# Norms with tokens along partitions and row sums accumulated by ScalarE's squares

## The chip, the cores and the metric

The program runs on one core of one Trainium2 chip. The metric is the device time of one execution in microseconds; lower is better. The engines are TensorE (PE, its weight loads PEld), VectorE (DVE), ScalarE (ACT), GpSimd (POOL) and SyncE (SP), which here only issues DMAs.

## What is computed

A stack of four blocks over 4096 tokens of 128 features: a latent attention block (MLA), six layers of local attention and feed-forward (L0), a block with a convolution, a gated recurrence and a feed-forward (gru), and two more local layers (L1). Each block is followed by a layer norm over the features of `x + block(x)`; inside each local layer stands one more norm, and inside gru three root-mean-square norms:

```python
def _layernorm(x, axis=-1, eps=1e-05):
    m = jnp.mean(x, axis=axis, keepdims=True)
    v = jnp.var(x, axis=axis, keepdims=True)
    return (x - m) / jnp.sqrt(v + eps)

# in each local layer, on tokens of which half the features are shifted by one token
mu = x.mean(-1, keepdims=True)
var = ((x - mu) ** 2).mean(-1, keepdims=True)
xn = (x - mu) / jnp.sqrt(var + 1e-05) * g + bln

def _rmsnorm(x, gamma):
    n = jnp.sqrt(jnp.sum(x * x, axis=-1, keepdims=True))
    return x / jnp.maximum(n, 1e-12) * math.sqrt(x.shape[-1]) * (gamma + 1.0)
```

## The kernel before

The activations lie in SBUF as 128 features on partitions by 4096 tokens along the free axis (`xa`, `xb`, `xres`, and the normalised `hn`). The program is a sequence of phases. Each is a block with one program for each engine, and a barrier of all engines ends it. Semaphores inside a phase order the engines.

`Norm.phase` is one such phase. It goes over 8 chunks of 512 tokens, two at a time (`pairs`). With the features on partitions, a mean over features is a sum over partitions, so TensorE makes it:

- L165: for a layer norm, centring. Each term is a product with a centring matrix (`center`, or `center_a` and `center_b` for the unshifted and the shifted half); the terms add up in a PSUM bank, `cen(n)`. An rms norm has no such step and reads its source from SBUF.
- L196: ScalarE squares the 512 columns.
- L173: a product with `mean` (every entry 1/128) puts the variance of each token on all 128 partitions, `var(n)`.
- L225 (rms only): VectorE floors it. L204 and L210: ScalarE takes Ln, and Exp of minus one half of it, a first guess of the inverse root.
- L234, L242, L247: VectorE does a Newton step in three operations. L253: it multiplies the centred values with the result.
- L185 or L188: ScalarE writes the chunk, with gain and bias (`gain`) or plain.
- L261: if there is an `out2`, GpSimd copies the chunk there.

All of these work on 128x512 elements. On ScalarE the order is written out by hand: squares of a pair, the writes of the pair before, both Ln, both Exp. VectorE goes through the steps pair by pair. Over the program the phase is executed 15 times: one inner norm in each of the six L0 and two L1 layers (`gain`, `bias`, out to `hn`), four outer norms (`out2=m.xres`), and three rms norms. In two of the outer norms SP loads weights and tables of the next block (`sp_work`).

Of the kernel before, what the change touches and what calls it, by code (L numbers as in the profile page):

```python
# [8 lines left out]
ALU = mybir.AluOpType  # L9
# [38 lines left out]
class Machine:  # L48


    def __init__(self, nc, ctx):
# [12 lines left out]
        self.mean = sb("mean", [P, P])  # L64
# [33 lines left out]
class Norm:  # L98


    def __init__(self, m):
        self.m = m
        self.sq, at = m.carve(0, [P, 2, HALF])
        self.lnv, at = m.carve(at, [P, 2, HALF])
        self.y0, at = m.carve(at, [P, 2, HALF])
        self.t1, at = m.carve(at, [P, 2, HALF])
        self.t2, at = m.carve(at, [P, 2, HALF])
        self.t3, at = m.carve(at, [P, 2, HALF])
        self.un, at = m.carve(at, [P, 2, HALF])
        self.fl, at = m.carve(at, [P, 2, HALF])  # L110
        self.s_cen = m.sem("norm_centred")
        self.s_sq = m.sem("norm_squared")
        self.s_var = m.sem("norm_variance")
        self.s_floor = m.sem("norm_floored")
# [5 lines left out]
        self.s_un = m.sem("norm_scaled")  # L120
        self.s_out = m.sem("norm_written")

    def phase(self, kind, terms=None, src=None, gain=None, bias=None, out=None, out_at=0, out2=None, sp_work=None):
# [5 lines left out]
        nc, m, s = self.m.nc, self.m, self  # L129
        layer = kind == "layer"  # L130

        ln_scale = 2.0 ** 24
        floor = 1e-24 / P
        eps = NORM_EPS if layer else 0.0
        CH = TOK // HALF
        pairs = [(n, n + 1) for n in range(0, CH, 2)]

        def cen(n):
            return m.psum[:, n % 4, :]

        def var(n):
            return m.psum[:, 4 + n % 4, :]

        def chunk(buf, n, at=X0):
            return buf[:, at + n * HALF:at + (n + 1) * HALF]

        with nc.Block() as block:  # L147
            if sp_work:
                block.sync(sp_work)

            @block.tensor
            def _(pe):
                pe.sem_inc(s.s_cen, LEAD)
                pe.sem_inc(s.s_var, LEAD)
                for pair in pairs:
                    for n in pair:
                        if not layer:
                            break

                        pe.wait_ge(s.s_un, after(n - 4))  # L160
                        for i, (mat, buf, shifted) in enumerate(terms):

                            cut = 1 if shifted and n % 2 == 0 else 0
                            at = X0 + n * HALF + cut - shifted
                            mm = nc.tensor.matmul(cen(n)[:, cut:HALF], mat[:, :], buf[:, at:at + HALF - cut], start=i == 0, stop=True,  # L165
                                                  skip_group_check=True)
                        mm.then_inc(s.s_cen, 1)
                    for n in pair:

                        pe.wait_ge(s.s_sq, after(n))  # L170

                        pe.wait_ge(s.s_t1, after(n - 4))
                        nc.tensor.matmul(var(n), m.mean[:, :], s.sq[:, n % 2, :], start=True, stop=True, skip_group_check=True).then_inc(s.s_var, 1)  # L173

            @block.scalar
            def _(act):
                act.preload_act_table_set("natural_log_exp_and_others")
                for x in (s.s_sq, s.s_ln, s.s_y0, s.s_out):
                    act.sem_inc(x, LEAD)

                def finish(n):

                    act.wait_ge(s.s_un, after(n))
                    if gain is not None:
                        nc.scalar.activation(chunk(out, n, out_at), s.un[:, n % 2, :], ACT.Identity, scale=gain,  # L185
                                             bias=bias if bias is not None else 0.0).then_inc(s.s_out, 1)
                    else:
                        nc.scalar.activation(chunk(out, n, out_at), s.un[:, n % 2, :], ACT.Copy).then_inc(s.s_out, 1)  # L188

                for pair in pairs:  # L190
                    for n in pair:

                        act.wait_ge(s.s_var, after(n - 2))
                        if layer:
                            act.wait_ge(s.s_cen, after(n))
                        nc.scalar.activation(s.sq[:, n % 2, :], cen(n) if layer else chunk(src, n), ACT.Square).then_inc(s.s_sq, 1)  # L196
                    for n in pair:
                        if n >= 2:
                            finish(n - 2)
                    for n in pair:  # L200

                        act.wait_ge(s.s_var if layer else s.s_floor, after(n))
                        act.wait_ge(s.s_y0, after(n - 2))
                        nc.scalar.activation(s.lnv[:, n % 2, :], var(n) if layer else s.fl[:, n % 2, :], ACT.Ln, scale=ln_scale,  # L204
                                             bias=eps * ln_scale).then_inc(s.s_ln, 1)
                    for n in pair:
                        act.wait_ge(s.s_ln, after(n))

# [2037 lines left out]
```

## Time and profile before

| | us |
|---|---|
| median of 3 runs | 6055.45 |
| lowest and highest | 6046.13, 6065.56 |
| the profiled execution | 6047.62 |
| its span, first to last instruction | 6045.8 |

| engine | busy us | share of the span |
|---|---|---|
| TensorE | 5180.8 | 86% |
| VectorE | 3982.2 | 66% |
| ScalarE | 3674.3 | 61% |
| GpSimd | 3081.5 | 51% |

The shares are averages over phases with different limits. A phase is read from the time line, which lists the instructions in order of their start; instructions of one kind that follow each other are merged into a row with their count.

### The profile page before, as it was taken

The page shows a single profiled execution, that of the slowest core. Times are in us where ns is not written, and L with a number is a line of the kernel's source. Part 1 is how long each engine was busy: PE and PEld are TensorE (multiplying, and loading weights), DVE is VectorE, ACT ScalarE, POOL GpSimd, SP SyncE. Part 2 cuts the span into 40 slices and gives each one's busy share as a digit, 9 for nine tenths or more (in the row PEclk, how much of TensorE's full clock was granted, in tenths as well). Part 3 has the DMA queues.
Part 4 walks back from the last instruction along what each step waited for, and adds up shares of the span by engine and source line. Part 5 has one row for each costly group of instructions (what it writes and reads, how often), then busy time and mean ns, then how long its engine had stood idle before and what let it go on. Part 6 is the DMA issues. An engine that isn't in the chain of part 4 may idle for free. (4 is left out here: it accounts for less than half of the span.)

```text
span 6045.8 us, 196293 instructions
## 1 busy us (share of the span) xinstructions
PE 5180.8 (86%) x77434; PEld 3176.5 (53%) x77434; DVE 3982.2 (66%) x5953; ACT 3674.3 (61%) x8150; POOL 3081.5 (51%) x3879
## 2 busy tenths in 40 slices
PE   3888799988998899889988998899974678888887
PEld 1333266646664566456654666466631236645653
DVE  2777577746774677557755776477644558856884
ACT  2666577736774577557764776477632336644663
POOL 0000188817882688458844886388700026624660
PEclk7899899989998999999989999899996789999999
DMA  2100011101110111111110111111100000000000
GB/s 89 29 24 23 31 38 38 38 22 37 38 38 28 31 38 38 34 26 39 38 36 23 38 38 29 30 38 38 34 17 4 0 24 0 0 7 4 0 0 21
DMA packets 151849, 166.12 MB, mean 27 GB/s; under 512 B 47167, under 2 KB 116828, under 8 KB 149468
## 3 DMA queue, kind: packets, MB, share of 16 engines
q1 hardware_dynamic: 151004, 154.43, 9.5%
q8 instruction: 582, 9.54, 0.7%
q14 instruction: 263, 2.15, 0.1%
HBM read 45.07 MB, written 8.39 MB: 9 GB/s over the span
## 5 line engine op out<-in xcount | busy, mean ns | idle before, releaser
L1216 POOL TENSOR_TENSOR arena<-arena 128x1024 f32<-128x1024 f32 x384 | 906.2, 2360 | 618.3 <-DVE arena L1150 367.5
L1134 ACT ACTIVATE arena<-psum 64x256 f32<-64x256 f32 x1536 | 581.8, 379 | 401.5 <-PE psum L1052 388.2
L974 PE MATMUL psum<-arena 128*128 128x512 f32 x1536 | 747.1, 610 | 82.3 <-ACT arena L1079 58.1
L1222 POOL TENSOR_TENSOR arena<-arena,att_rinv 128x1024 f32<-128x1024 f32 x384 | 731.5, 1905 | 30.1
L1165 DVE TENSOR_REDUCE att_mx<-psum 128x8 f32<-128x512 f32 x384 | 265.5, 691 | 646.9 <-PE psum L1015 646.9
L261 POOL COPY xres<-xa 128x512 f32<-128x512 f32 x32 | 19.4, 616 | 1160.4 <-ACT xa L188 1160.4
L314 PE MATMUL psum<-hn,ffn_w 128*114 (+3 forms) x972 | 454.3, 619 | 118.5 <-ACT L332 118.5
L1146 DVE TENSOR_TENSOR arena<-psum,arena 128x1024 f32<-128x1024 f32 x384 | 465.9, 1213 | 99.6 <-ACT arena L1085 99.6
L1150 DVE TENSOR_TENSOR arena<-psum,arena 128x512 f32<-128x512 f32 x768 | 489.9, 678 | 0.0
L1052 PEld LDWEIGHTS psum<-arena 64*64 64x64 f32 x24576 | 398.6, 136 | 157.0 <-issue 156.9
L1061 PE MATMUL psum<-arena 128*128 128x128 f32 x3072 | 458.5, 294 | 19.9 <-ACT arena L1134 19.9
L1681 DVE TENSOR_REDUCE arena<-psum 128x1 f32<-128x512 f32 (+3 forms) x768 | 380.1, 551 | 133.0 <-PE psum L1584 107.6
L1158 DVE TENSOR_REDUCE att_ssq<-arena 128x16 f32<-128x1024 f32 x384 | 463.1, 1206 | 0.0
L1052 PE MATMUL psum<-arena 64*64 64x32 f32 x24576 | 440.7, 221 | 10.3 <-issue 8.4
L985 PE MATMUL psum<-ident,arena 128*128 128x128 f32 x3072 | 421.9, 281 | 25.6 <-POOL arena L1222 25.2
L1227 POOL TENSOR_TENSOR arena<-arena,att_rden 128x512 f32<-128x512 f32 x384 | 401.0, 1044 | 48.7 <-DVE att_rden L1179 48.7
L974 PEld LDWEIGHTS psum<-arena 128*128 128x128 f32 x1536 | 269.0, 196 | 288.9 <-issue 225.6
L1034 PE MATMUL psum<-arena 128*64 128x256 f32 x3072 | 418.1, 393 | 0.0
L1657 ACT ACTIVATE arena<-psum 128x512 f32<-128x512 f32 (+3 forms) x768 | 322.9, 493 | 152.8 <-PE psum L1635 92.7
L1061 PEld LDWEIGHTS psum<-arena 128*128 128x128 f32 x3072 | 383.8, 196 | 55.6 <-ACT arena L1134 21.3
L1085 ACT ACTIVATE arena<-psum 128x1024 f32<-128x1024 f32 x384 | 386.8, 1007 | 14.7 <-PE psum L974 14.6
L1117 ACT ACTIVATE arena<-psum 128x512 f32<-128x512 f32 x384 | 230.5, 600 | 261.8 <-PE psum L1024 260.2
(217 smaller groups left out, 11397.2 us busy)
## 6 DMA issues: line engine op xcount, KB each, us to landing
arena<-arena SPq DMA_DIRECT2D x768, 64.0 KB, 2.0
arena<-arena SPq DMA_DIRECT2D x1536, 32.0 KB, 2.1
arena<-parts SPq DMA_DIRECT2D x384, 32.0 KB
arena<-in_L_wqkv SPq DMA_DIRECT2D x7, 1536.0 KB, 6.6
parts<-arena SPq DMA_DIRECT2D x16, 384.0 KB, 2.9
arena<-in_L_wo SPq DMA_DIRECT2D x7, 512.0 KB, 7.2
arena<-in_rope_L SPq DMA_DIRECT2D x2, 1408.0 KB, 6.1
ffn_w<-in_L_w SPq DMA_DIRECT2D x8, 341.0 KB
```

What stands on the lines that cost most here:

```text
L314: nc.tensor.matmul(bank[0:HC[c], c, :], s.w1[:, off[which] + HO[c]:off[which] + HO[c] + HC[c]], m.hn[:, at], start=True, stop=True, skip_g ...
L974: mm = nc.tensor.matmul(ps[:, side, :], s.h[:, tile % NT, :], att.wqkv[:, at:at + GW], start=True, stop=True, skip_group_check=True)
L985: mm = nc.tensor.transpose(bank[:, c * P:(c + 1) * P], s.qkr[:, n % 2, side, c * P:(c + 1) * P], m.ident[:, :])
L1034: mm = nc.tensor.matmul(ps[HD * p:HD * (p + 1), 2, b * GW // 2:(b + 1) * GW // 2], s.h[:, tile % NT, HD * b:HD * (b + 1)], att.wqkv[:, at: ...
L1052: mm = nc.tensor.matmul(ps[out, 5 + p, at:at + 32], v, s.et[rows, c, 32 * b:32 * (b + 1)], start=True, stop=True, skip_group_check=True)
L1061: mm = nc.tensor.matmul(p_wo, att.wo[:, 4 * split(n)[1] + c, :], s.ot[:, c, :], start=c == 0, stop=True, skip_group_check=True)
L1134: ins = nc.scalar.activation(dst, src, ACT.Copy)
L1146: nc.vector.tensor_tensor(s.cos[:, :, :].rearrange("p a (h d) -> p a h d", d=HD), src, tabs[:, :, 0, :].unsqueeze(2).to_broadcast([P, 2, G ...
L1150: ins = nc.vector.tensor_tensor(to[:, :, :, a * H2:(a + 1) * H2], src[:, :, :, (1 - a) * H2:(2 - a) * H2], tabs[:, :, 1, a * H2:(a + 1) * ...
L1158: nc.vector.reduce_sum(s.ssq[:, :], s.sq[:, :].rearrange("p (h d) -> p h d", d=HD), AX_X).then_inc(s.s_squares_summed, 1)
L1216: nc.gpsimd.tensor_tensor(flat(s.qkr[:, n % 2, :, :]), flat(s.cos[:, :, :]), flat(s.sin[:, :, :]), ALU.add).then_inc(s.s_rotated, 1)
L1222: nc.gpsimd.tensor_tensor(qk, qk, s.rinv[:, :].unsqueeze(2).to_broadcast([P, 2 * GH, HD]), ALU.mult).then_inc(s.s_normalised, 1)
```

## The change

The norm works on tokens along partitions. For each tile of 128 tokens TensorE takes the tokens as the stationary operand and the centring matrix as the moving one, so that the centred tile comes out with tokens on partitions (`pe_turn`); for an rms norm it transposes the tile. ScalarE squares each tile of 128 columns with `accum_out`, which gives the sum over the features of each token: four operations, and four sums, for a chunk. The product with `mean` is gone, and with it the matrix and its load. Ln, Exp, the floor and the Newton step work on these 128x4 sums. VectorE multiplies the chunk with the result, broadcast along the features; TensorE transposes the four tiles back (`pe_back`), and ScalarE writes the chunk from PSUM. The factor 1/128 moves into constants.

For shifted tokens the first tile of a sequence reads from `edge`, four tiles that GpSimd fills at the start of the phase. The copy to `out2` is a DMA on SP's queue, after `sp_work`. The chunks are no longer taken in pairs: each engine has its steps in an order with up to three chunks under way. The initial increments of the semaphores (LEAD) are replaced by waits that are left out for chunks that don't exist.

```diff
+        def pe_turn(pe, n):
+            done(pe, s.s_un, n - 4)
+            for i in range(PER):
+                tile = PER * n + i
+                seq, at = tile // TILES, X0 + tile * P
+                to = turned(n)[:, i * P:(i + 1) * P]
+                if not layer:
+                    mm = nc.tensor.transpose(to, src[:, at:at + P], m.ident[:, :])
+                    continue
+                for k, (mat, buf, shifted) in enumerate(terms):
+                    tokens = buf[:, at - shifted:at - shifted + P]
+                    if shifted and seq and tile % TILES == 0:
+                        pe.wait_ge(s.s_edge, SEQS)
+                        tokens = s.edge[:, seq, :]
+                    mm = nc.tensor.matmul(to, tokens, mat[:, :], start=k == 0, stop=True, skip_group_check=True)
+            mm.then_inc(s.s_turned, 1)
+
+        def pe_back(pe, n):
+            done(pe, s.s_un, n)
+
+            done(pe, s.s_out, n - 4)
+            for i in range(PER):
+                mm = nc.tensor.transpose(back(n)[:, i * P:(i + 1) * P], s.un[:, n % 2, i * P:(i + 1) * P], m.ident[:, :])
+            mm.then_inc(s.s_back, 1)
+
+        def act_square(act, n):
+            done(act, s.s_turned, n)
...
+            for i in range(PER):
+                cols = slice(i * P, (i + 1) * P)
+                ins = nc.scalar.activation(s.sq[:, n % 2, cols], turned(n)[:, cols], ACT.Square, accum_out=s.ssq[:, n % 2, i:i + 1])
+            ins.then_inc(s.s_sq, 1)
+
+        def act_guess(act, n):
+            done(act, s.s_sq if layer else s.s_floored, n)
+
+            done(act, s.s_y0, n - 2)
+            nc.scalar.activation(s.lnv[:, n % 2, :], (s.ssq if layer else s.floored)[:, n % 2, :], ACT.Ln, scale=scale,
+                                 bias=eps * scale).then_inc(s.s_ln, 1)
...
+        def dve_scale(dve, n):
+            done(dve, s.s_t3, n)
+
+            done(dve, s.s_back, n - 2)
+            nc.vector.tensor_tensor(heads(s.un[:, n % 2, :]), heads(turned(n)), s.t3[:, n % 2, :].unsqueeze(2).to_broadcast([P, PER, P]),
+                                    ALU.mult).then_inc(s.s_un, 1)
...
+                    if sp_work:
+                        sp_work(sp)
+                    if out2 is not None:
+                        for n in range(CH):
+                            done(sp, s.s_out, n)
+                            sp.dma_start(chunk(out2, n, out_at), chunk(out, n, out_at)).then_inc(s.s_copied, 16)
+                        sp.wait_ge(s.s_copied, 16 * CH)
 
             @block.tensor
             def _(pe):
...
+                for n in range(-3, CH):
+                    step(pe_turn, pe, n + 3)
+                    step(pe_back, pe, n)
 
             @block.scalar
             def _(act):
                 act.preload_act_table_set("natural_log_exp_and_others")
...
+                for n in range(-2, CH + 1):
+                    step(act_guess, act, n + 1)
+                    step(act_square, act, n + 2)
+                    step(act_write, act, n - 1)
 
             @block.vector
             def _(dve):
...
+                for n in range(-1, CH):
+                    step(dve_newton, dve, n)
+                    step(dve_floor, dve, n + 1)
+                    step(dve_scale, dve, n)
+
+            if edges:
                 @block.gpsimd
                 def _(pool):
...
+                    buf = [buf for _, buf, shifted in terms if shifted][0]
+                    nc.gpsimd.memset(s.edge[:, :, 0:1], 0.0).then_inc(s.s_edge, 1)
+                    for seq in range(1, SEQS):
+                        at = X0 + seq * SEQ
+                        nc.gpsimd.tensor_copy(s.edge[:, seq, 1:P], buf[:, at:at + P - 1]).then_inc(s.s_edge, 1)
```

## Rows read from the trace of the kernel before

**Rows 1.** The page: the span, and engines with busy us and share.

```profile
span 6045.8 us, 196293 instructions
PE 5180.8 (86%) x77434; PEld 3176.5 (53%) x77434; DVE 3982.2 (66%) x5953; ACT 3674.3 (61%) x8150; POOL 3081.5 (51%) x3879
```

**Rows 2.** Time line of an inner norm: start us, us, engine, line, operation, count, idle before.

```profile
1250.44 2.07 PE L165 MATMUL psum<-xb,center_a 128*128 128x512 f32 x2 [2.21 <-DVEq L218]
...
1263.09 1.52 ACT L185 ACTIVATE hn<-arena,ffn_vec 128x512 f32<-128x512 f32 x2 [1.39 <-DVE arena L253]
...
1266.12 1.29 DVE L234 SCALAR_TENSOR_TENSOR arena<-psum,arena 128x512 f32<-128x512 f32 x2 [2.47 <-ACT arena L210]
...
1269.73 1.28 DVE L253 TENSOR_TENSOR arena<-psum,arena 128x512 f32<-128x512 f32 x2
1270.45 1.52 ACT L185 ACTIVATE hn<-arena,ffn_vec 128x512 f32<-128x512 f32 x2 [2.87 <-DVE arena L253]
...
1285.17 1.52 ACT L185 ACTIVATE hn<-arena,ffn_vec 128x512 f32<-128x512 f32 x2 [3.84 <-DVE arena L253]
```

**Rows 3.** Groups by line: count, then busy us, mean ns, idle before.

```profile
L234 DVE SCALAR_TENSOR_TENSOR arena<-psum,arena 128x512 f32<-128x512 f32 x120 | 77.3, 686 | 240.7 <-ACT arena L210 240.7
...
L253 DVE TENSOR_TENSOR arena<-psum,arena 128x512 f32<-128x512 f32 x96 | 61.4, 679 | 0.0
```

**Rows 4.** Time line of an outer norm: its start and end.

```profile
692.65 1.13 PE L165 MATMUL psum<-xres,center 128*128 128x512 f32 x2 [3.12 <-DVEq L218]
...
727.35 1.22 POOL L261 COPY xres<-xa 128x512 f32<-128x512 f32 x2 [5.86 <-ACT xa L188]
```

**Rows 5.** Time line of an rms norm: start, two writes a pair apart, end.

```profile
4542.32 1.28 ACT L177 ACT_TABLE_LOAD   x1 [17.88 <-PEq L95]
4543.62 1.15 ACT L196 ACTIVATE arena<-xa 128x512 f32<-128x512 f32 x2
...
4569.82 1.33 ACT L185 ACTIVATE hn<-arena 128x512 f32<-128x512 f32 x2 [7.08 <-DVE arena L253]
...
4581.35 1.33 ACT L185 ACTIVATE hn<-arena 128x512 f32<-128x512 f32 x2 [7.08 <-DVE arena L253]
...
4588.61 1.34 ACT L185 ACTIVATE hn<-arena 128x512 f32<-128x512 f32 x2 [3.84 <-DVE arena L253]
```

**Rows 6.** Time line of TensorE: 128x128 f32 passes at half and at full clock.

```profile
1246.44 1.80 PE L1061 MATMUL psum<-arena 128*128 128x128 f32 x8 [1.66 <-ACT arena L1134]
...
4990.15 1.05 PE L577 MATMUL psum<-arena 128*128 128x128 f32 x8
4991.04 1.04 PE L556 MATMUL psum<-ident,arena 128*128 128x128 f32 x8
```

**Rows 7.** Busy time in stretches; PEclk is granted TensorE clock, 1.00 being full.

```profile
1250.00:1254.00 4.00, 3.56 (x5) 1.70 (x6) 0.00 (x0) 1.26 (x1) 0.00 (x0) 0.55 0.00 0
1254.00:1258.00 4.00, 4.00 (x10) 1.60 (x10) 0.00 (x0) 2.18 (x4) 0.00 (x0) 1.00 0.00 0
...
4559.00:4590.00 31.00, 7.56 (x8) 2.35 (x8) 17.45 (x28) 12.93 (x24) 0.00 (x0) 0.56 0.00 0
```

**Rows 8.** ScalarE: a 128x128 group by line, and small operations on the time line.

```profile
L1657 ACT ACTIVATE arena<-psum 128x128 f32<-128x128 f32 x128 | 29.4, 277 | 39.1 <-PE psum L1635 38.8
...
5605.98 0.21 ACT L603 ACTIVATE att_lnv<-att_ssq 128x16 f32<-128x16 f32 x1
5606.22 0.22 ACT L607 ACTIVATE att_y<-att_lnv 128x16 f32<-128x16 f32 x1
5606.34 0.58 ACT L614 ACTIVATE arena<-psum 128x512 f32<-128x512 f32 x1
```

**Rows 9.** VectorE: a small operation, by line.

```profile
L1179 DVE RECIPROCAL att_rden<-att_den 128x8 f32<-128x8 f32 x384 | 78.0, 203 | 13.2
```

**Rows 10.** DMA issues on the page: count, KB each, us to landing.

```profile
arena<-arena SPq DMA_DIRECT2D x768, 64.0 KB, 2.0
...
parts<-arena SPq DMA_DIRECT2D x16, 384.0 KB, 2.9
```

More of the change, by code:

```diff
@@ L120, in __init__ @@
         self.s_un = m.sem("norm_scaled")
+        self.s_back = m.sem("norm_turned_back")
         self.s_out = m.sem("norm_written")
+        self.s_copied = m.sem("norm_copied")
     def phase(self, kind, terms=None, src=None, gain=None, bias=None, out=None, out_at=0, out2=None, sp_work=None):
         nc, m, s = self.m.nc, self.m, self
+        CH, PER = self.CH, self.PER
         layer = kind == "layer"
-        ln_scale = 2.0 ** 24
-        floor = 1e-24 / P
-        eps = NORM_EPS if layer else 0.0
@@ L135, in phase, with turned, back, heads @@
-        CH = TOK // HALF
-        pairs = [(n, n + 1) for n in range(0, CH, 2)]
-        def cen(n):
+        edges = layer and any(shifted for _, _, shifted in terms)
+        scale = 2.0 ** 17
+        eps = P * NORM_EPS if layer else 0.0
+        floor = 1e-24
+        def turned(n):
             return m.psum[:, n % 4, :]
-        def var(n):
+        def back(n):
             return m.psum[:, 4 + n % 4, :]
+        def heads(ap):
+            return ap.rearrange("p (t d) -> p t d", t=PER)
@@ new lines, in act_write, with dve_floor @@
+        def act_write(act, n):
+            done(act, s.s_back, n)
+            if gain is not None:
+                nc.scalar.activation(chunk(out, n, out_at), back(n), ACT.Identity, scale=gain,
+                                     bias=bias if bias is not None else 0.0).then_inc(s.s_out, 1)
+            else:
+                nc.scalar.activation(chunk(out, n, out_at), back(n), ACT.Copy).then_inc(s.s_out, 1)
+        def dve_floor(dve, n):
+            done(dve, s.s_sq, n)
+            done(dve, s.s_ln, n - 2)
+            if not layer:
+                nc.vector.tensor_scalar(s.floored[:, n % 2, :], s.ssq[:, n % 2, :], floor, None, ALU.max).then_inc(s.s_floored, 1)
@@ new lines, in dve_scale, with step, _ @@
+        def dve_scale(dve, n):
[3 more added lines that the diff above has]
+                                    ALU.mult).then_inc(s.s_un, 1)
+        def step(part, eng, n):
+            if 0 <= n < CH:
+                part(eng, n)
+        with nc.Block() as block:
+            if sp_work or out2 is not None:
+                @block.sync
+                def _(sp):
+                    if sp_work:
[5 more added lines that the diff above has]
+                        sp.wait_ge(s.s_copied, 16 * CH)
@@ L151, in _ @@
             @block.tensor
             def _(pe):
[L153 to L173, printed above, removed]
+                for n in range(-3, CH):
+                    step(pe_turn, pe, n + 3)
+                    step(pe_back, pe, n)
@@ L177, in _ @@
                 act.preload_act_table_set("natural_log_exp_and_others")
[L178 to L207, printed above, removed]
-                        act.wait_ge(s.s_t3, after(n - 2))
-                        nc.scalar.activation(s.y0[:, n % 2, :], s.lnv[:, n % 2, :], ACT.Exp, scale=-0.5,
-                                             bias=12 * float(np.log(2.0))).then_inc(s.s_y0, 1)
@@ L256, in phase @@
-            if out2 is not None:
+                for n in range(-1, CH):
[3 more added lines that the diff above has]
+            if edges:
                 @block.gpsimd
                 def _(pool):
-                    for n in range(CH):
-                        pool.wait_ge(s.s_out, after(n))
-                        nc.gpsimd.tensor_copy(chunk(out2, n, out_at), chunk(out, n, out_at))
+                    buf = [buf for _, buf, shifted in terms if shifted][0]
[3 more added lines that the diff above has]
+                        nc.gpsimd.tensor_copy(s.edge[:, seq, 1:P], buf[:, at:at + P - 1]).then_inc(s.s_edge, 1)
```

87 lines of the change are left out of this document (37 added, 50 removed).

## The prediction, made before the changed kernel ran

> **What bounds the kernel now.** I began with the page: TensorE is busy for 86% of the span, but it is a mean over many stages [rows 1], so it says nothing of the norms. The time line shows them as stages that stand alone: a barrier, a table load, the norm, a barrier. The code runs 15: 8 inner ones (six in the L0 loop, two in L1), 4 outer ones (with the second copy `out2`) and 3 of kind "rms"; all three engines wait for one another in them. In an inner one the first matmul starts at 1250.44 and the last write ends at 1286.69 (1285.17 + 1.52): 36.25 us for 8 chunks. Pair follows pair every 7.36 us, from the write at 1263.09 to the one at 1270.45, so 3.68 us a chunk [rows 2]. What fills the period: VectorE's add at 1266.12 to the multiply's end is 1269.73 + 1.28 = 1271.01, 4.89 us of four full-width operations for each of two chunks; then, through ScalarE's write, Ln and Exp, the next pair starts. VectorE waits each time for the Exp (L210): 240.7 us in all [rows 3]. So the stage is bound by a ring of VectorE and ScalarE, one pair at a time, and TensorE has slack. An outer phase takes 692.65 to 728.57 (727.35 + 1.22), 35.92 us, its last 0.7 us GpSimd's copy [rows 4]. An rms phase takes 4543.62 to 4589.95, 46.33 us, 11.53 a pair [rows 5]: its floor operations are queued on VectorE between the Newton steps, so the ring is longer. Together: 8 x 36.25 + 4 x 35.92 + 3 x 46.33 = 573 us, 9.5% of the span. They are all the change can shorten.
>
> **What goes.** The product with the mean matrix (L173), and the full-width Ln, Exp and three Newton operations: the sum of squares becomes one number for each token, so these work on 128x4 elements in place of 128x512. (The matrix product is what made the sums here; no VectorE row sum stands in this kernel before.) The pairs go too: each engine now has an order with up to three chunks in flight.
>
> **What comes on TensorE.** A 128x128x128 f32 product is two passes. At full clock 8 passes of L577 start at 4990.15 and the next group at 4991.04: 0.89 us [rows 6]. A turn in a layer norm is 4 tiles x 2 terms = 16 passes, 1.78 us, and the turn back 8 passes, 0.89: 2.67 us a chunk. In an rms norm both are transposes, 1.78 together. At half clock 8 passes took 1.80 us with a last one of about 0.42, so 0.197 apart [rows 6], and the first turn, which is cold, takes 16 x 0.197 + 0.4 = about 3.6 us to its end. The clock starts an inner norm at 0.55 and is at 1.00 from 1254 on [rows 7]; TensorE will be as dense as it is there.
>
> **What comes on ScalarE.** A small operation that waits for the one before starts 0.24 us after it (L603 to L607), and one that doesn't 0.12 (L607 to L614) [rows 8]. So Ln and Exp cost 0.36. A 128x128 operation from PSUM lasts 0.277 [rows 8]. What the row sum adds is in no row: I take the sum to be read out by a step of its own. Low end: four squares that overlap like independent ones (0.277 less the 0.10 by which L607 overlaps its successor is about 0.17) plus 0.12, 0.29 each. High end: the square in full, and a dependent small operation after it that hides nothing, 0.277 + 0.24 = 0.52. I take 0.40, the square in full and then 0.12, because the read can't begin before the square is done but what follows needs nothing of it. A gain from it is excluded: nothing is taken from the square. Four make 1.60. The write is 1.52 - 0.80 = 0.72 in an inner norm [rows 2], about 0.60 in the others. ScalarE then has 0.36 + 1.60 + 0.72 = 2.68, with waits 2.70 us a chunk (inner), 2.56 (outer), 2.58 (rms).
>
> **VectorE** has three dependent small operations, each 0.203 us as in L1179 [rows 9], plus some 0.05 of signalling, and one full-width multiply of 0.68 [rows 3]: 1.45 us, hidden by both others. The turn back of chunk n stands three turns behind the turn of n, 8 us at this period; square, guess, Newton and multiply need some 6 after the turn began, so no ring closes. The floor of an rms chunk is issued while ScalarE writes (0.6 us), and is hidden; if that cover were gone it would cost some 0.3 a chunk, 7 us in all. GpSimd's three edge copies (128x127 each, under the 0.61 of a 128x512 one, half of 1.22 [rows 4]) have the first two chunks' turns, over 5 us, to finish in.
>
> **The phases.** Inner: 3.6 to the first square, 8 x 2.70, and at the end the drain: after the last Exp come 0.75 Newton, 0.73 multiply, 1.15 turn back = 2.6, of which two earlier writes fill 1.4, so 1.2. That is 26.4 us against 36.25: 9.85 saved, x8 = 79. Outer: TensorE's way gives 1.7 lost to the cold clock + 8 x 1.78 + 4 x 0.89 = 19.5 to the last turn, then square 1.8, write 0.6, guess 0.4, Newton and multiply 1.5, turn back 1.15, write 0.63 = 25.6. The copy of xres is now on SP's queue, behind the loads of `sp_work` and before the phase's end; 64 KB land in 2.0 us and 384 KB in 2.9 [rows 10], so 256 KB in about 2.5, of which only the last chunk's stands on the path: 28.1 against 35.92, 7.8 saved, x4 = 31. Where a load of the next family waits first, the copies still have some ten microseconds of the phase to catch up. rms: the table load at 4542.32 gives the start; TensorE starts about then and half-clock transposes end near 4544.7, 1.1 after the old first square; 1.1 + 8 x 2.58 + 1.3 = 23.0 against 46.33: 23.3 saved, x3 = 70. Sum 180 us. The profiled execution took 6047.6 (span 6045.8), 7.8 less than the median of the runs: 6055.4 - 180 = **5875 us**. TensorE's idle at the end of a norm shrinks to the last write and the barrier; if that keeps the clock up, the cold start of the next stage goes too, which by the 4 us at 0.55 [rows 7] costs about 1.8 us: at most 15 x 1.8 = 27 us. I count nothing for it but let the low end take it in.
>
> **The rivals.** *The row sums are cheap* (0.29 each): then TensorE bounds the layer norms; inner 25.8 (10.45 x 8 = 84), outer 31, rms 1.1 + 8 x 2.14 + 1.3 = 19.5 (26.8 x 3 = 80): 195, **5860**. For it: squares are independent. Against it: one accumulator is shared. *They are dear* (0.52): inner 3.6 + 8 x 3.18 + 1.2 = 30.2 (6.0 x 8 = 48), outer 32 (3.9 x 4 = 16), rms 26.9 (19.4 x 3 = 58): 122, **5933**. ScalarE becomes the bound everywhere. *Transposes don't raise the clock*: an rms norm now has nothing else on TensorE, and the clock there was low before, 0.56 at a busy share of a quarter [rows 7]. At half clock its passes take 2 x 1.78 = 3.56 a chunk, 8 x 3.56 + 1 = 29.5 a phase in place of 23.0: 18 us less gain, near **5893**. That transposes don't engage the full clock is what the Trainium skill says (TensorE: Matmul & The Clock Gate, Part 4: PE-mode transpose); the f32 transposes of L556, eight in 1.04 us, ran at full speed right behind matmuls [rows 6], so the trace does not decide it. *Slower*: the clock stays at 1.2 GHz in all norms. A layer chunk takes 3 x 1.78 = 5.34 us on TensorE, 44.3 a phase with the ends, 46.8 outer: 8 x 8.0 + 4 x 10.9 = 108 lost against 3 x 16.8 = 50 won, near **6113**. It decides from 36.25 - 5 = 31 us for 8 chunks, 3.9 each, that is a mean clock under about 0.7. Against it: before, the clock reached 1.00 after some four microseconds in the same stage [rows 7], with similar work. *It doesn't shorten them*, each engine's order stalling on a wait not seen: as ScalarE needs 3.9 a chunk for this, 0.7 us for each square, over twice its own row.
>
> **How the numbers follow.** Forecast (some 5862 to 5905) 0.50; cheap sums, or clock kept up afterwards (below 5862) 0.17; dear sums 0.19; transposes at half clock 0.09; no gain 0.02; slower 0.03. The range 5840 to 5945 takes in both ends of the row sum and the clock on either side. 0.3% (18 us) is about what a measurement of this kernel can tell from no change: faster 0.95, same 0.02, slower 0.03.
>
> **What would show it.** In an inner phase: the period of writes at 2.7 us a chunk, ScalarE nearly without idle, four squares in 1.6 us; the phase 26 us long; the rms phase 23, with the granted clock at 1.00 after its start; SP's last copy landing some 2.5 us after the last write. Wrong would be: squares with their sums far from 0.4 us, TensorE at 5 us a chunk, SP's copies late behind the loads, or VectorE's small operations much above 0.25.

## The result and the profile after

The changed kernel takes 5821.9 us (5818.8 to 5825.5), the kernel before 6059.8 in the same comparison: a ratio of 0.961, 95% interval 0.959 to 0.963, 238 us less. The forecast was 5875, in 5840 to 5945. The direction and the mechanism held, but the gain was 58 us larger than forecast and the time lies below the range. The profiled execution took 5824.5 us, with this span and these engines on its page (they answer to [rows 1]):

```profile
span 5822.7 us, 199926 instructions
PE 5135.2 (88%) x78922; PEld 3319.9 (57%) x78922; DVE 3815.1 (66%) x5953; ACT 3653.2 (63%) x8990; POOL 3069.1 (53%) x3879
```

The profiled spans differ by 223 us. I summed the 15 norms in the two traces, each from its first to its last instruction, signalling included: 587.7 us before, 349.2 after, 238.5 less, which is the whole difference of the medians. The other 15 us lie in the L0 stages between norms, which the change doesn't touch: between the second and the seventh norm they take 2940 us in the trace before, 2958 in the one after, and from 2940 to 2962 in the twelve traces below, where their code is the same again. They vary from execution to execution; no cost of the change is seen there. So from here on I compare the sums of the norms. They vary too, by when the granted clock rises in an inner norm: of the eight in this trace, six last 24.4 to 24.6 us at a mean clock of 0.85, and two 23.3 and 22.9 at 0.92 and 0.94. In pool_copy below, whose edit leaves inner norms alone, four of the eight are short ones, and their sum is 2.6 us smaller for that alone. A few us in a sum show nothing, then; small effects are read from norms at like clock.

The time line of an inner norm after, answering to [rows 2] (first turn, the writes, the drain):

```profile
1241.38 0.77 PE L176 MATMUL psum<-center_a,xb 128*128 128x128 f32 x2 [1.80 <-PEq L94]
...
1252.22 0.80 ACT L213 ACTIVATE hn<-psum,ffn_vec 128x512 f32<-128x512 f32 x1
...
1253.42 0.28 ACT L196 ACTIVATE arena<-psum 128x128 f32<-128x128 f32 x1
...
1253.60 0.19 ACT L196 ACTIVATION_READ_ACCUMULATOR arena<-psum 128x1 f32 x1
...
1253.69 0.27 ACT L196 ACTIVATE arena<-psum 128x128 f32<-128x128 f32 x1
...
1254.44 0.80 ACT L213 ACTIVATE hn<-psum,ffn_vec 128x512 f32<-128x512 f32 x1
...
1255.10 0.23 ACT L203 ACTIVATE arena<-arena 128x4 f32<-128x4 f32 x1
...
1255.36 0.21 ACT L208 ACTIVATE arena<-arena 128x4 f32<-128x4 f32 x1
1255.45 0.60 PE L184 MATMUL psum<-ident,arena 128*128 128x128 f32 x4
...
1264.76 0.78 ACT L213 ACTIVATE hn<-psum,ffn_vec 128x512 f32<-128x512 f32 x1 [1.19 <-PE psum L184]
```

The norm lasts from 1241.38 to 1265.54, 24.16 us where [rows 2] had 36.25. A chunk is written every 2.22 us in place of 3.68. Two things differ from the forecast. The turn back (L184) is four passes, `x4`, not eight. And a square with its sum takes 0.25 to 0.27 us, from the square at 1253.42 to the next at 1253.69: the read-out is an instruction of its own, as I supposed, 0.2 us long, but it starts 0.1 us before the square's end, and the next square starts 0.1 us before the read's. The four squares and the four reads end in the write 1.02 us after the first square.

The chain of work that ended last, in order of time, shows what sets the period of the last norm, an outer one (start, length in us, what):

```profile
5800.87 1.79 PE psum L176 x16
5802.66 0.44 PE psum L184 x4
5803.09 1.79 PE psum L176 x16
```

The chain runs through TensorE: 16 passes of a turn in 1.79 us, and the next turn 2.22 after it. The rest is the four passes of the turn back. ScalarE is busy too. These are the groups by line, and the busy times in two stretches, of an inner norm and of an rms norm (the same columns as [rows 3] and [rows 7]):

```profile
L196 ACT ACTIVATE arena<-psum 128x128 f32<-128x128 f32 x480 | 126.3, 277 | 41.8 <-PE psum L176 39.3
L196 ACT ACTIVATION_READ_ACCUMULATOR arena<-psum 128x1 f32 x480 | 99.3, 207 | 0.0
L242 DVE TENSOR_TENSOR arena<-psum,arena 128x512 f32<-128x512 f32 x120 | 83.0, 692 | 63.8 <-ACT arena L196 63.3
```

```profile
1253.00:1261.00 8.00, 7.93 (x72) 7.69 (x70) 4.10 (x16) 7.55 (x43) 0.00 (x0) 1.00 0.00 1
...
4464.00:4472.00 8.00, 4.82 (x33) 3.87 (x32) 5.07 (x21) 7.87 (x46) 0.00 (x0) 0.93 0.01 2
```

In the inner norm TensorE is busy for 7.93 of 8 us. In the rms norm ScalarE is, for 7.87. The rms norm's time line, answering to [rows 5]:

```profile
4457.07 1.28 ACT L270 ACT_TABLE_LOAD   x1 [19.56 <-PEq L94]
4457.10 3.64 PE L169 MATMUL psum<-ident,xa 128*128 128x128 f32 x16 [11.48 <-PEq L94]
4458.36 0.28 ACT L196 ACTIVATE arena<-psum 128x128 f32<-128x128 f32 x1
...
4468.60 0.70 ACT L213 ACTIVATE hn<-psum,arena 128x512 f32<-128x512 f32 x1
...
4470.60 0.71 ACT L213 ACTIVATE hn<-psum,arena 128x512 f32<-128x512 f32 x1
...
4476.15 0.69 ACT L213 ACTIVATE hn<-psum,arena 128x512 f32<-128x512 f32 x1 [0.74 <-PE psum L184]
```

From the first square to the last write it takes 18.48 us, where [rows 5] gave 46.33, with 2.0 us a chunk. The first square waits for nothing but the table load, as in the kernel before, where the forecast had it 1.1 us later behind the transposes: four tiles are four passes, and at half clock 16 of them took 3.64 us.

The first outer norm (695.35 to the last write's end at 716.28) takes 20.93 us. ScalarE then stands idle for 4.21 us until the next stage, where it was 2.11 before, because SP's last copy must land:

```profile
715.68 0.60 ACT L216 ACTIVATE xa<-psum 128x512 f32<-128x512 f32 x1 [0.81 <-PE psum L184]
...
720.49 0.31 ACT L2179 ACTIVATE att_mask<-hn 128x128 bf16<-128x128 f32 x1 [4.21 <-PEq L94]
```

The page has these copies at 2.3 us from issue to landing:

```profile
xres<-xa SPq DMA_DIRECT2D x32, 256.0 KB, 2.3
```

### The profile page after: what moved, and what is told of

It is laid out like the page before. It is cut to its first block and busy times, and to the rows that moved or that the text cites. A ratio compares the mean times of both kernels' runs of the same rounds, so it can differ in the third digit from the quotient of the medians.

```text
span 5822.7 us, 199926 instructions
## 1 busy us (share of the span) xinstructions
PE 5135.2 (88%) x78922; PEld 3319.9 (57%) x78922; DVE 3815.1 (66%) x5953; ACT 3653.2 (63%) x8990; POOL 3069.1 (53%) x3879
## 3 DMA queue, kind: packets, MB, share of 16 engines
q14 instruction: 271, 2.22, 0.1%
## 5 line engine op out<-in xcount | busy, mean ns | idle before, releaser
L494 POOL TENSOR_TENSOR arena<-arena,att_scale_qk 128x352 f32<-128x352 f32 x80 | 71.2, 927 | 1232.9 <-PEq L2176 596.3
L1014 PE MATMUL psum<-ident,arena 128*128 128x128 f32 x3072 | 421.7, 280 | 22.7 <-POOL arena L1251 22.7
L1114 ACT ACTIVATE arena<-psum 128x1024 f32<-128x1024 f32 x384 | 386.9, 1008 | 16.6 <-PE psum L1003 15.8
```

Source lines behind the costliest of these rows:

```text
L1014: mm = nc.tensor.transpose(bank[:, c * P:(c + 1) * P], s.qkr[:, n % 2, side, c * P:(c + 1) * P], m.ident[:, :])
```

## The experiments

Each is the changed kernel with the edit shown, named by its label. "Norms" is the sum over the 15 norms in the profiled execution, "period" the distance of two writes in the middle of an inner norm, and the ratio is against the kernel before.

| kernel | median us | ratio, 95% interval | norms us | period us |
|---|---|---|---|---|
| before | 6059.8 | | 587.7 | 3.68 |
| changed | 5821.9 | 0.961 (0.959 to 0.963) | 349.2 | 2.22 |
| back_two | 5852.4 | 0.966 (0.964 to 0.967) | 374.0 | 2.68 |
| squares_dear | 5827.0 | 0.962 (0.960 to 0.964) | 364.5 | 2.36 |
| both_dear | 5851.2 | 0.965 (0.963 to 0.967) | 386.9 | 2.68 |
| no_sums | 5799.4 | 0.957 (0.956 to 0.959) | 332.4 | 2.22 |
| one_term | 5783.8 | 0.956 (0.955 to 0.958) | 312.5 | 2.08 |
| rebuilt | 5901.3 | 0.975 (0.973 to 0.976) | 439.7 | 2.87 |
| shallow | 6081.7 | 1.005 (1.003 to 1.006) | 615.0 | near 6 |
| shallow_free | 5896.4 | 0.975 (0.973 to 0.976) | 431.8 | 2.7 |
| free | 5818.5 | 0.962 (0.960 to 0.963) | 349.7 | 2.22 |
| vector_sums | 5811.4 | 0.960 (0.958 to 0.961) | 347.0 | 2.22 |
| pool_copy | 5817.5 | 0.961 (0.959 to 0.962) | 344.3 | 2.22 |
| best | 5797.9 | 0.958 (0.957 to 0.960) | 337.1 | 2.22 |

### Two passes for the turn back

```diff
-                mm = nc.tensor.transpose(back(n)[:, i * P:(i + 1) * P], s.un[:, n % 2, i * P:(i + 1) * P], m.ident[:, :])
+                mm = nc.tensor.matmul(back(n)[:, i * P:(i + 1) * P], s.un[:, n % 2, i * P:(i + 1) * P], m.ident[:, :], start=True, stop=True, skip_group_check=True)
```

> The changed kernel, but the four tiles of a chunk are turned back by an ordinary f32 product with the identity (two passes each) in place of a transpose (one pass). Theory A (a chunk of a layer norm takes as long as TensorE's passes, 20 x 0.111 = 2.22 us, with ScalarE's 2.14 right behind): 24 passes make 2.66 us, so 8 x 0.44 = 3.5 us for each of 12 layer norms and about 0.5 at the end of each of 15, some +50 us against the changed kernel (5822), near 5870; the three rms norms grow by their ends only. Theory B (my forecast's periods were right and the surplus of the gain came from outside them: fill, drain, later stages): the period is already near 2.7 and nothing but the ends moves, +7 us.

The period went to 2.68 us, as 24 passes of 0.111 us need (2.66):

```profile
1264.34 0.80 ACT L213 ACTIVATE hn<-psum,ffn_vec 128x512 f32<-128x512 f32 x1
1267.02 0.80 ACT L213 ACTIVATE hn<-psum,ffn_vec 128x512 f32<-128x512 f32 x1
```

The norms grew by 25 us, half of what I expected. An inner norm grew by 1.95 on average, and by some 2.3 where the clock rises late in both (26.7 to 26.9 against 24.4 to 24.6), not 4.0. I had let all eight turns back count, but only four of them stand ahead of the last turn, 4 x 0.44 = 1.8, and the very last one adds its 0.44 at the end; the others fall where TensorE has gaps. My forecast's own sum had that right (4 x 0.89). The rms norms stayed (20.1 each). Theory B is out: the period was not near 2.7 in the changed kernel.

### Dearer squares, and both

```diff
+                nc.scalar.activation(s.extra[:, i, :], turned(n)[:, i * PER:(i + 1) * PER], ACT.Copy)
                 ins = nc.scalar.activation(s.sq[:, n % 2, cols], turned(n)[:, cols], ACT.Square, accum_out=s.ssq[:, n % 2, i:i + 1])
```

> The changed kernel with one more small copy (128x4, from PSUM) on ScalarE ahead of each square, which brings a square with its sum from the 0.25 us of the trace to about 0.35 to 0.37. Theory A: ScalarE needs 2.14 + 0.4 to 0.5 = 2.5 to 2.6 us a chunk and becomes the bound of the layer norms: +0.3 to 0.4 a chunk, 96 chunks, and +0.4 to 0.5 for 24 rms chunks, so +40 to +50 us. Theory C (TensorE bounds the layer norms with room to spare): only the rms norms grow, +11 us.

> Both edits together: two passes for each tile turned back, and the extra small copy ahead of each square. Theory A (the period is the larger of the two engines' needs): 2.66 against 2.5 to 2.6, so little over the two-pass kernel in the layer norms, and the rms norms as in the kernel with dear squares: +55 to +65 us against the changed kernel, near 5882, which is about the forecast of 5875 rebuilt from its two mis-sized terms. If the needs added up instead, it would be +90 to +100.

An extra 128x4 operation costs ScalarE only 0.05 us, not the 0.10 to 0.12 that I gave it:

```profile
1254.34 0.17 ACT L199 ACTIVATE arena<-psum 128x4 f32<-128x4 f32 x1
...
1254.39 0.29 ACT L203 ACTIVATE arena<-psum 128x128 f32<-128x128 f32 x1
...
1254.55 0.22 ACT L203 ACTIVATION_READ_ACCUMULATOR arena<-psum 128x1 f32 x1
...
1254.64 0.19 ACT L199 ACTIVATE arena<-psum 128x4 f32<-128x4 f32 x1
```

So the square was 0.30, and the period rose by 0.14, to 2.36. ScalarE's need rose by 0.27 a chunk (the rms norms, which ScalarE bounds, went from 1.99 to 2.26): 0.2 by the four copies, the rest around Ln and Exp. The edit was little over half as strong as meant, and the median moved by less than the runs can tell; the norms by 15 us, an rms norm by 2.2. Theory C, that only the rms norms would grow, is against the periods. With both edits the period is 2.68, the same as with the two-pass turn back alone: the larger need rules, the needs don't add. But the sums of the norms do rise by 38 us, near 25 + 15: what the maximum hides in the period shows again in the rms norms and in fill and drain.

### No sums, and one term

The first leaves `accum_out` away and sets the sums to a constant, so its norms don't normalise; the second leaves out the second term of each layer norm's turn.

```diff
-                ins = nc.scalar.activation(s.sq[:, n % 2, cols], turned(n)[:, cols], ACT.Square, accum_out=s.ssq[:, n % 2, i:i + 1])
+                ins = nc.scalar.activation(s.sq[:, n % 2, cols], turned(n)[:, cols], ACT.Square)
```

> The changed kernel without the row sums: the squares don't accumulate, the sums are set to a constant once in each norm, so the norms don't normalise. It takes away the four accumulator reads of a chunk. Theory A: ScalarE falls to about 1.8 us a chunk, but TensorE keeps the 96 layer chunks at 2.22, so they stay; the 24 rms chunks, which ScalarE bounds, go from 1.99 to about 1.65: -8 us, and 0.3 less in each fill or end (-5): about -10 to -13 us. Theory D (ScalarE alone bounds all norms): -0.33 x 120 = -40 us.

```diff
-                for k, (mat, buf, shifted) in enumerate(terms):
+                for k, (mat, buf, shifted) in enumerate(terms[:1]):
```

> The changed kernel with one term in place of two in the turn of every layer norm (the shifted half, or the block's result, is left out, so the output is another one). TensorE needs 12 passes a chunk, 1.33 us in place of 2.22; ScalarE's 2.14 is now the bound. Theory A: the period falls by 0.08 to 0.1 only, 12 x 8 x 0.1 = -10 us, and the first turn, cold, is 1.7 us shorter, of which the table load hides some: 12 x 1.5 = -18: about -28 us, near 5795. If TensorE alone bounded the layer norms, 96 x 0.89 = -85 us.

These find the two bounds. Without the read-outs four squares stand in 0.64 us where it was 1.02 (so a sum costs 0.09 us), yet the period stays at 2.22 to the hundredth:

```profile
1249.95 0.79 ACT L197 ACTIVATE arena<-psum 128x128 f32<-128x128 f32 x4 [0.53 <-PE psum L177]
1250.59 0.80 ACT L216 ACTIVATE hn<-psum,ffn_vec 128x512 f32<-128x512 f32 x1
...
1252.82 0.80 ACT L216 ACTIVATE hn<-psum,ffn_vec 128x512 f32<-128x512 f32 x1
```

In the rms norms, which ScalarE bounds, the chunk falls from 1.99 to 1.63 us, four times 0.09, and each norm by 3.1 us. In all no_sums gained 17 us of the norms where I expected 10 to 13; part of the surplus is the clock, which rose early in five of its eight inner norms.

With 12 passes in place of 20, TensorE's need falls by 0.89 us, and the period by 0.14 only:

```profile
1249.64 0.80 ACT L213 ACTIVATE hn<-psum,ffn_vec 128x512 f32<-128x512 f32 x1
1251.72 0.80 ACT L213 ACTIVATE hn<-psum,ffn_vec 128x512 f32<-128x512 f32 x1
```

So a layer chunk is TensorE's 2.22, and ScalarE's 2.08 stands 6% behind. one_term saved 37 us in the norms, not 28: 3.3 in an inner norm, of which 8 x 0.14 = 1.1 is the period and the rest lies mostly in the shorter cold turns of the start: the first write comes 7.8 us after the norm's start, where it was 10.9.

### The forecast's two terms put back

```diff
-                    mm = nc.tensor.transpose(to, src[:, at:at + P], m.ident[:, :])
+                    mm = nc.tensor.matmul(to, src[:, at:at + P], m.ident[:, :], start=True, stop=True, skip_group_check=True)
...
+                for j in range(3):
+                    x = nc.scalar.activation(s.extra[:, i, j, :], turned(n)[:, (3 * i + j) * PER:(3 * i + j + 1) * PER], ACT.Copy)
                 ins = nc.scalar.activation(s.sq[:, n % 2, cols], turned(n)[:, cols], ACT.Square, accum_out=s.ssq[:, n % 2, i:i + 1])
```

(and the turn back in two passes, as above)

> My forecast's two terms put into the changed kernel: every tile is transposed by an f32 product with the identity (two passes, in the rms norms' first turn too), and three small copies (128x4) stand ahead of each square, at the 0.05 us that one cost in the kernel with dear squares, so that a square with its sum takes 0.40 in place of 0.25 us. If these two terms are the whole error, the 15 norms take together what the forecast gave them, about 58 us more than in the changed kernel, with a chunk of an inner norm near 2.7 to 2.75 us: near 5880. If something else of the gain was missed, the run stays below 5865; if the two terms were too small in the copy too, it is above 5890.

The norms rose by 90 us, not 58, and the run is at 5901, above the 5890 that I named as a limit. The two terms are more than large enough to carry the error of the forecast, and it had a smaller error of the other sign. The time line shows it, with a square at 0.41 us and a period of 2.87 where the forecast had 2.70:

```profile
1265.74 0.92 ACT L219 ACTIVATE hn<-psum,ffn_vec 128x512 f32<-128x512 f32 x1
...
1266.41 0.35 ACT L209 ACTIVATE arena<-arena 128x4 f32<-128x4 f32 x1
...
1266.79 0.20 ACT L214 ACTIVATE arena<-arena 128x4 f32<-128x4 f32 x1
...
1266.95 0.30 ACT L200 ACTIVATE arena<-psum 128x4 f32<-128x4 f32 x3
...
1268.62 0.92 ACT L219 ACTIVATE hn<-psum,ffn_vec 128x512 f32<-128x512 f32 x1
```

From the Ln (1266.41) to the next work (1266.95) pass 0.54 us, where I took 0.36: when operations queue closely behind a long one, the Ln itself lasts longer (0.35, not 0.22) and the Exp waits for its end. The rms norms grew by 8.2 each, of which 8 x 0.79 = 6.3 by the chunk, from 1.99 to 2.78: the squares' 0.15 x 4 = 0.60 and 0.19 around Ln and Exp. The other 1.9 lie in start and drain, where their two-pass turns stand too; I did not part them further.

### The order

```diff
-                for n in range(-3, CH):
-                    step(pe_turn, pe, n + 3)
+                for n in range(-1, CH):
+                    step(pe_turn, pe, n + 1)
...
-                for n in range(-2, CH + 1):
+                for n in range(-1, CH):
+                    step(act_square, act, n + 1)
                     step(act_guess, act, n + 1)
-                    step(act_square, act, n + 2)
-                    step(act_write, act, n - 1)
+                    step(act_write, act, n)
```

> The changed kernel's operations in a shallow order: TensorE turns chunk n+1 and then turns chunk n back, ScalarE squares, guesses, writes; one chunk of lead where the changed kernel has three. Theory A with a ring: from a turned chunk to its turn back lie square 1.0, guess 0.6, Newton 0.6, multiply 0.7 and signals 0.2, 3.1 us, against one period and one turn; 3.1 - P + 2.22 = P gives P = 2.66 in a layer norm, +0.44 a chunk or +3 us each, x12 = 37, and in an rms norm ScalarE's 1.0 + 0.25 + 0.5 + 0.6 = 2.35 against 1.99, +8 for three: +40 to +45 us, near 5865. If the small operations alone made the gain and the order nothing, it stays within 10 us of 5822.

This run lost the whole gain and more: 6082 us, 0.5% slower than before, with the same operations. Its time line:

```profile
1264.90 0.86 PE L184 MATMUL psum<-ident,arena 128*128 128x128 f32 x4 [1.96 <-DVE arena L242]
...
1268.55 0.43 PE L176 MATMUL psum<-center_b,xb 128*128 128x128 f32 x2
1269.01 0.28 ACT L196 ACTIVATE arena<-psum 128x128 f32<-128x128 f32 x1 [2.43 <-PE psum L176]
...
1270.19 0.69 DVE L242 TENSOR_TENSOR arena<-psum,arena 128x512 f32<-128x512 f32 x1 [4.88 <-ACT arena L196]
...
1270.93 0.66 PE L184 MATMUL psum<-ident,arena 128*128 128x128 f32 x4 [1.96 <-DVE arena L242]
1271.43 0.39 PE L176 MATMUL psum<-center_a,xb 128*128 128x128 f32 x2
```

VectorE's multiply of a chunk stood idle for 4.88 us and then started when ScalarE's squares of the *next* chunk were done. The ring that I had drawn has no such wait. It is in the code: `dve_floor(n + 1)` stands ahead of `dve_scale(n)`, and waits for `s_sq` of chunk n+1 in layer norms too, where it has no operation. In the shallow order that ties the turn n+1 to the turn back of n. The granted clock fell as well: the turn passes stand 0.43 apart for a pair from 1265.56 to 1268.55, half speed, after TensorE's gap of 1.96 us ahead of 1264.90. An equal gap ahead of 1270.93 was followed by passes at full speed first (a pair in 0.22 at 1271.43) and by half speed from 1272.15 on. So I took the wait away (it guards only the floor's own operands):

```diff
-            done(dve, s.s_sq, n)
-
-            done(dve, s.s_ln, n - 2)
             if not layer:
+                done(dve, s.s_sq, n)
+                done(dve, s.s_ln, n - 2)
```

> The shallow order again, without one wait: the floor step of VectorE, which has no work in a layer norm, still waits there for the squares of the chunk after, and stands ahead of the multiply. In the shallow order that closes a ring (turn n+1, squares n+1, multiply n, turn back n, turn n+2), near 4.4 us at full clock and up to 6.5 at half: 5.8 was seen. If that wait made the loss, a layer chunk falls to 2.7 to 3.2 us and the run to 5865 to 5900. If the shallow order is slow by itself (the clock falls in TensorE's gaps whatever waits), it stays above 6000.

> The changed kernel in its own order without the same wait. There the multiply of a chunk waits for the squares of the next (63 us of VectorE's idle time in all), but its result is wanted only about two chunks later: theory A expects nothing, within 5 us of the changed kernel in time and within 2 us in the sum of the 15 norms. If the multiply were on the ring, some 0.3 us a chunk would go, -30 us.

In the shallow order the wait was worth 183 us of the norms (615.0 to 431.8). Its writes now stand 2.22 and 3.25 us apart by turns, 2.7 in the mean, as my ring gave for the first run:

```profile
1258.37 0.76 ACT L213 ACTIVATE hn<-psum,ffn_vec 128x512 f32<-128x512 f32 x1
1261.62 0.76 ACT L213 ACTIVATE hn<-psum,ffn_vec 128x512 f32<-128x512 f32 x1
1263.84 0.76 ACT L213 ACTIVATE hn<-psum,ffn_vec 128x512 f32<-128x512 f32 x1
```

In the changed kernel's own order the same edit does nothing (349.7 against 349.2), though the group L242 above shows 63.8 us of idle time before the multiply: with three chunks of lead nobody waits for its result. Against `free`, the shallow order without the wait costs 82 us of the norms; about a third of the 238 us gained. Of the 82, 45 lie in the twelve layer norms and 37 in the three rms norms, where the edit changes nothing: the floor there is an operation, and ahead of the multiply it still waits for the squares of the next chunk.

```profile
4502.20 0.17 DVE L223 TENSOR_SCALAR arena<-arena 128x4 f32<-128x4 f32 x1 [2.77 <-ACT arena L196]
4502.28 0.69 DVE L241 TENSOR_TENSOR arena<-psum,arena 128x512 f32<-128x512 f32 x1
```

Their chunk takes 4.01 us in `shallow` and in `shallow_free` alike, at a granted clock of 0.50, where I had expected 2.35. So the 82 us are the price of the short lead in this order of steps, the rms norms' wait and their clock with it; the lead by itself was not parted from them.

### Where the sums and the copy are made

The first edit squares a chunk in one operation and lets VectorE sum it; the second gives the copy to GpSimd again, as L261 did; the third joins them, with VectorE's sums in the layer norms only.

```diff
-            for i in range(PER):
-                cols = slice(i * P, (i + 1) * P)
-                ins = nc.scalar.activation(s.sq[:, n % 2, cols], turned(n)[:, cols], ACT.Square, accum_out=s.ssq[:, n % 2, i:i + 1])
-            ins.then_inc(s.s_sq, 1)
+            nc.scalar.activation(s.sq[:, n % 2, :], turned(n), ACT.Square).then_inc(s.s_sq, 1)
...
+            nc.vector.tensor_reduce(s.ssq[:, n % 2, :], heads(s.sq[:, n % 2, :]), AX_X, ALU.add).then_inc(s.s_summed, 1)
```

> The changed kernel with the row sums moved: ScalarE squares a chunk in one operation of 512 columns without a sum, and VectorE sums the squares (128x4 from 128x512, about 0.69 us by the row of such a reduction). Layer norms: ScalarE falls to about 1.65 us a chunk, VectorE rises to about 2.0 with its waits, TensorE's 2.22 stays the bound, so nothing in the period and some 0.2 in the ends. rms norms: VectorE needs 0.17 + 0.55 + 0.69 + 0.69 and waits, 2.2 to 2.4 against 1.99 a chunk: +2 to +3 us each. In all +5 to +15 us, about 5835: where the sums are made hardly matters as long as TensorE bounds. A rival (ScalarE's 2.14 is as much a bound as TensorE's 2.22): a little faster, -5.

```diff
-                            sp.dma_start(chunk(out2, n, out_at), chunk(out, n, out_at)).then_inc(s.s_copied, 16)
+                        nc.gpsimd.tensor_copy(chunk(out2, n, out_at), chunk(out, n, out_at))
```

> The changed kernel with the second copy of the outer norms on GpSimd again, chunk by chunk, in place of SP's DMAs. The DMA of 256 KB landed 2.3 us after its issue in the trace; GpSimd's copy of a chunk took 0.62. So each of 4 outer norms ends some 1.5 to 2 us earlier: -6 to -8 us, near 5815. Rival: the end of these norms is bound by something else (the loads of the next family on SP, the barrier) and nothing moves.

> A version to beat both: layer norms with one square of 512 columns and VectorE's row sum (their sum of times fell by 4 us with it), rms norms with ScalarE's accumulated sums as in the changed kernel, the outer norms' second copy on GpSimd. From the two runs before: -4 and about -4 us, so 5812 to 5816, if they add; as GpSimd's copy stretches VectorE's small operations beside it (0.16 to 0.59 us), and VectorE now has more to do, the sum may be -4 only.

vector_sums is no slower: 2 us less in the norms, an inner norm 0.6 us shorter on average, an rms norm 0.5 longer; in the whole time the intervals overlap. Most of the 0.6 is the clock, which rose early in five of its eight inner norms; at like clock they are 0.1 to 0.2 us shorter. The period stays at TensorE's 2.22, so where the row sums are made doesn't matter here.

pool_copy gave 4.9 us of norms, less than I expected, and the sum misleads. 2.6 of it are inner norms, which the edit leaves alone, and its first outer norm began at half clock, where that of the changed kernel began at full, and is 1.9 us longer. The three outer norms that began at full clock in both traces are the fair comparison: 22.5 to 22.7 us for 23.7 to 24.2, 1.2 to 1.6 shorter each, so about 5 for four, near the lower end of the 6 to 8 expected. The wait after the last write fell by 2.1 us (from 4.21 to 2.13), but in these three the last write came 0.6 later. In the drain of every outer norm VectorE's Newton operations, 0.16 us alone, run beside GpSimd's copies; one in each lasted 0.59, and five 0.32. These are the first outer norm's:

```profile
714.21 0.61 POOL L282 COPY xres<-xa 128x512 f32<-128x512 f32 x1 [0.20 <-ACT xa L216]
714.25 0.59 DVE L236 SCALAR_TENSOR_TENSOR arena<-arena 128x4 f32<-128x4 f32 x1
...
716.76 0.60 ACT L216 ACTIVATE xa<-psum 128x512 f32<-128x512 f32 x1 [1.85 <-PE psum L184]
```

A 0.16 us operation lasted 0.59, nearly the length of the copy beside it. The Trainium skill says so (SBUF — State Buffer, Who interferes with whom: a VectorE instruction with two SBUF inputs contends with a GpSimd one that reads SBUF), and this trace agrees. The DMA on SP's queue has no such cost; it pays with 2.3 us of landing.

Joined, the edits gave 5797.9 us, 0.958 of the kernel before, and 12 us less in the norms than the changed kernel. That is more than the single gains. 6.6 us lie in the outer norms (2.0 to 2.3 in each of the three that began at full clock), 5.5 in the inner ones (0.4 to 0.5 each at like clock), none in the rms norms. In this kernel the Newton steps of the drain keep their 0.16 us, as ScalarE's and VectorE's new order sets them beside the copies, not under them. Against `free`, measured beside it on the same chip, it is 20.6 us faster, with no overlap of the runs (5796.6 to 5802.3 against 5815.4 to 5820.1). It beats both kernels. Why its inner norms gain more than vector_sums' is not shown. The multiply starts 0.60 us after the row sum's start here, and 0.72 in vector_sums, whose floor step waits for the sum to be done; no run changed this alone.

## Why the prediction was wrong

- What bounds the kernel before, and that only the 573 us of norms can shrink: right. The medians differ by the norms' 238 us.
- "The turn back 8 passes, 0.89": wrong, and the first of the two terms that failed. I read a price from an L577 group (an f32 product: two passes a tile) and gave it to transposes, with "in an rms norm both are transposes, 1.78 together". The row of L556 beside it also has eight passes, but they turn eight tiles. The count decides: L1024's transposes, four tiles at a time for the 384 copies that ScalarE makes of them, are 1536 passes in the trace before, four each. An f32 transpose of a tile is one pass.

```profile
L1024 PE MATMUL psum<-ident,arena 128*128 128x128 f32 x1536 | 235.1, 276 | 3.0 <-POOL arena L1227 3.0
```

  A layer chunk needs 2.22 us of TensorE, not 2.67, an rms chunk 0.9, not 1.78.
- "I take 0.40": wrong, the second term. It measured 0.25, below my low end of 0.29. I supposed that the read-out can't begin before the square is done, and added 0.12 for it at the least; it overlaps the square and costs 0.09. The smallest step in my rows, 0.12, was no floor: a 128x4 copy between squares cost 0.05.
- Both had to be wrong together for this result. A two-pass turn back with the cheap squares gives 2.68 and 5852 us (back_two), and both terms together 2.87 and 5901 us (rebuilt); both lie inside the range. Dear squares of 0.40 with a one-pass turn back were not run. By the forecast's own sum for ScalarE they would give 2.70, and as rebuilt's 2.87 is above the 2.66 of its TensorE, an estimate from that run is 2.87 too. My cheap-sums rival kept 2.67 for TensorE, so no case of mine reached 2.22, and the range ended above the result.
- Ends and fills: an inner norm 24.16 us for 26.4 forecast, an rms norm 18.5 for 23.0. An outer one, 20.9 and 2.1 more of waiting for the copy than before had behind it, is 23.0 where 28.1 was forecast: the turns and turns back count there too, and TensorE met the start of all four at full clock, where the forecast took 1.7 us for a cold one. The copy's landing was sized rightly (2.5 forecast, 2.3 measured). Ln and Exp were under-sized, as rebuilt shows.
- The rival "transposes don't raise the clock" is out: in the rms norm TensorE does nothing but transposes, and the granted clock from 4464 to 4472 is 0.93. It was 0.50 for the first 7 us and again in the drain (4472 to 4478), and cost nothing, as ScalarE was the bound: the three rms norms last 20.07, 20.06 and 20.06 us at mean clocks of 0.67, 0.73 and 0.67. (With one pass a tile, half clock would not have bounded them either: 8 x 0.22 = 1.8 us a chunk. The sum of this rival has a slip too, 3 x 6.5 is 19.5 and not 18.) The Trainium skill's sentence (TensorE: Matmul & The Clock Gate, Part 4: PE-mode transpose) does not hold for these f32 transposes.
- The rivals "slower" and "doesn't shorten" did not come, but what they suppose can happen: shallow ran at 0.65 of the clock over a norm, by a wait not seen, and was 0.5% slower than the kernel before. I had read the waits of `dve_floor` as belonging to its operation.
- The clock after a norm: ScalarE's table load and the barrier keep TensorE idle for 3.6 us before the feed-forward, and it starts at half clock as before (0.50 from 1266 to 1270). The 27 us at the low end were not there.

## What to carry to other kernels

Reducing along the free axis makes statistics so small that their operations nearly vanish, and the turns that this needs are cheap if they are one-pass transposes; count passes against tiles before a price is taken over from a row. In a pipeline written out by hand the lead of the first engine and every wait, those of steps without work too, decide as much as the operations: the same operations took 5818 us or 6082. When two engines are within a few per cent of the bound, an error in one price hides behind the other, and the range must take in the case that both are cheap.

## What the runs showed of the hardware that I had not expected

- An accumulated row sum on ScalarE is an own instruction of 207 ns that adds only 0.09 us to a stream of squares, and a 128x4 copy adds 0.05.
- Operations of ScalarE that start close behind one another show longer rows: a 128x128 square 0.27 to 0.29 us in the changed kernel, up to 0.42 in rebuilt, where the distance from square to square is the 0.25 us and three copies of 0.05.
- GpSimd's copy holds VectorE's small operations with two SBUF inputs for nearly its own length (0.59 us in place of 0.16).
- In the shallow order TensorE came back at half clock after one gap of 1.96 us and at full clock, for a microsecond, after the next of the same length, while in the rms norm, busy for 4.82 of 8 us, it ran at 0.93.
- The same inner norm lasts 22.9 or 24.6 us by when the granted clock rises in it (mean 0.94 or 0.85).
